# One more semaphore wait ahead of each scatter of expert outputs in a fused attention and mixture-of-experts kernel

## The edit

Before the scatter of tile i, GpSimd now also waits until TensorE has finished the second layer of tile i + 1 in its bank. The last tile has no such wait. No other line changes.

```diff
                         if i == 0:
                             gp.wait_ge(s_yi, 1)
                         read(gp, ("y", i))
+                        if i + 1 < NT:
+
+                            filled(gp, ("y", i + 1))
                         gp.indirect_dma_start(YD, bass.IndirectOffsetOnAxis(YI[:, i:i + 1], 0), YS[:, i % YRING, :], None)\
                           .then_inc(s_y[i % YRING], 16)
```

## The computation

```python
xn = layernorm(x)
s = attention(xn)                          # 16 heads of 8, causal, layer norm, projection
# second branch:
h2 = rmsnorm(xn2, ln2_w)                   # xn2 = xn + gated attention @ Wo + bo
top1 = argmax(h2 @ Wr + br)                # one of 8 experts for each token
u = h2 @ W1[top1] + b1[top1]               # 128 -> 512
act = u[..., :256] * sigmoid(u[..., 256:])
y = act @ W2[top1] + b2[top1]              # 256 -> 128
g = silu(xn2 + y)
out = x + s * g
```

## The kernel as it stood

| what | before |
|---|---|
| median of 3 runs | 802.71 us (802.42 to 803.16) |
| profiled execution | 803.12 us, span 801.4 us |
| busy: TensorE, VectorE, ScalarE, GpSimd | 725.6, 557.1, 579.4, 184.3 us |
| granted clock of TensorE, mean | 0.991 |
| scatters of expert outputs (L774) | 23, mean 982 ns, started from 700.3 to 776.3 us |
| GpSimd's idle time just before them | 54.2 us, released by VectorE's eviction (L1466) |
| VectorE's wait for the loaded outputs (L1533) | 7.1 us in 3 waits, longest 5.6 |

### Profiler output for the unedited kernel

How to read it: one execution, slowest core, us unless ns; L and a number is a source line. 1 busy time by engine, 2 the same in 40 slices (tenths; PEclk the granted TensorE clock), 3 DMA queues, 4 the chain that set the end, 5 groups by cost and what they waited for, 6 DMA issues and landing times.

```text
span 801.4 us, 28722 instructions
## 1 busy us (share of the span) xinstructions
PE 725.6 (91%) x12293; PEld 333.9 (42%) x12293; DVE 557.1 (70%) x1488; ACT 579.4 (72%) x682; POOL 184.3 (23%) x356
## 2 busy tenths in 40 slices
PE   1388999999999999999999999989999899999994
PEld 1233343434444444443434444443443334556652
DVE  6977345887887777767688788677877677344426
ACT  1177887787777887888777878766667677877772
POOL 4363113101121103110311031010310435225241
PEclk9999999999999999999999999999999999999997
DMA  4222342042030002000300021000000043254413
GB/s 123 61 64 63 124 139 83 2 78 74 6 119 3 3 2 77 4 3 2 110 13 3 3 73 49 2 3 2 3 3 2 28 154 91 59 158 139 155 38 91
DMA packets 33956, 44.29 MB, mean 55 GB/s; under 512 B 6582, under 2 KB 26422, under 8 KB 33830
## 3 DMA queue, kind: packets, MB, share of 16 engines
q1 hardware_dynamic: 32438, 39.62, 16.7%
q0 software_dynamic: 1248, 2.57, 0.9%
q10 hardware_dynamic: 144, 0.27, 0.2%
HBM read 31.88 MB, written 10.24 MB: 53 GB/s over the span
## 4 chain that ended last, share of the span: by engine, by line
PE 70%; DVE 17%; ACT 6%; issue 6%; DMA 1%; POOL 0%; POOLq 0%; DVEq 0%; ACTq 0%
PE PS L1008 25%; PE PS L986 22%; PE PS L956 14%; PE PS L915 7%; ACT PR L889 5%; DVE MP L1312 5%; DVE PS L1309 2%; PE PS L1018 1%; DVE KA L1233 1%; DVE OT L1332 1%; DMA XN<-in_x 1%; ACT FC L876 0%; DVE KA L1195 0%; DVE QA L1213 0%; PE PS L1105 0%
## 5 line engine op out<-in xcount | busy, mean ns | idle before, releaser
L889 ACT ACTIVATE PR<-PS 128x1024 f32<-128x1024 f32 (+1 forms) x576 | 531.3, 976 | 119.8 <-PE PS L986 116.8
L986 PE MATMUL PS<-QA,KA 74*32 74x512 bf16 (+3 forms) x5120 | 334.6, 350 | 10.5 <-ACT PR L889 9.3
L1312 DVE TENSOR_REDUCE MP<-PS 128x1 f32<-128x512 f32 x384 | 255.0, 689 | 75.7 <-PE PS L956 74.5
L1008 PE MATMUL PS<-PR,VA 128*18 128x512 f32 (+3 forms) x2560 | 288.0, 530 | 1.5 <-POOL PR L711 1.1
L956 PE MATMUL PS<-KA,QA 72*32 72x512 bf16 (+3 forms) x2560 | 229.2, 350 | 13.8 <-DVE MP L1312 7.5
L711 POOL TENSOR_SCALAR_AFFINE_SELECT PR<-PR 128x256 f32<-128x256 f32 x256 | 102.4, 417 | 445.3 <-ACT PR L889 440.5
L986 PEld LDWEIGHTS PS<-QA,KA 74*32 74x32 bf16 x5120 | 129.2, 97 | 166.5 <-ACT PR L889 72.5
L1309 DVE CUSTOM_DVE_ANT_0 PS<-PS,CON 128x128 f32<-128x128 f32 (+3 forms) x256 | 124.0, 503 | 44.9 <-PE PS L956 42.0
L956 PEld LDWEIGHTS PS<-KA,QA 72*32 72x32 bf16 x2560 | 69.5, 94 | 136.5 <-DVE MP L1312 54.9
L1008 PEld LDWEIGHTS PS<-PR,VA 128*18 128x18 f32 x2560 | 73.1, 99 | 50.6 <-issue 13.7
L1309 DVE DVE_READ_ACCUMULATOR2_ANT MP<- 128x1 f32 x256 | 36.2, 141 | 0.0
(11 more groups left out here) (170 smaller groups left out, 381.0 us busy)
## 6 DMA issues: line engine op xcount, KB each, us to landing
QA<-q_parts SPq DMA_DIRECT2D x96, 96.0 KB
QA<-in_W SPq DMA_DIRECT2D x16, 450.0 KB, 3.4
KA<-k_parts SPq DMA_DIRECT2D x48, 96.0 KB
KA<-in_W SPq DMA_DIRECT2D x7, 450.0 KB
q_parts<-QA SPq DMA_DIRECT2D x4, 384.0 KB, 2.6
q_parts<-KA SPq DMA_DIRECT2D x4, 384.0 KB, 3.7
expert_tokens<-ZERO SPq DMA_DIRECT2D x1, 1483.5 KB, 10.7
QA<-expert_tokens SPq DMA_DIRECT2D x5, 258.0 KB, 5.2
```

The lines of the kernel that those rows point to most:

```text
L889: act.activation(PR[:, (2 * n + p) % RING, :, 0:w], PS[:, 2 * p:2 * p + 2, 0:w], ACT.Exp)\
L986: last = pe.matmul(PS[r:r + STRIP, hh, start:start + CH - q0], KA[0:ROWS, b, kb // BPC, 0 if ffn else hh, key:key + STRIP], QA[0:ROWS, b, ...
L1008: last = pe.matmul(PS[STRIP * hh:STRIP * hh + 2 * VW, 6, q0:CH], VA[:, slot % 2, kb, hh, VW * (1 - place):VW * (3 - place)], PR[:, (2 * n ...
L1312: dve.reduce_max(top, bank, AX).then_inc(s_mr, 1)
```

## Measured

The edit hardly moved the run time (-0.32%).

| | before | after |
|---|---|---|
| median | 802.41 us (31 runs) | 799.46 us (30 runs) |
| ratio | | 0.9968 (95% interval 0.9961 to 0.9975) |
| profiled execution, span | 803.12 us, 801.4 us | 798.39 us, 796.7 us |
| first gate activation (tanh) of the 23 expert tiles to the last | 78.5 us | 73.6 us |
| last gate activation to the end | 30.8 us | 32.3 us |

The change takes 3 us off. The two profiled executions differ by 4.7 us, of which 1.3 us arose before the first gate activation, where no scatter of expert outputs had left yet; the expert tiles took 5.0 us less and the end 1.5 us more. The expert tiles themselves, then, became faster, against the forecast, and the end slower, as forecast.

What follows compares the result with a forecast made beforehand. The prediction took TensorE to set the pace, so the steady part loses nothing; a later start of 0.3 and landing of 0.4 us at the end add 0.7 us to 802.7, giving 803.4 us, range 802.4 to 804.7.

Steps and rivals of the forecast that it cites:

- The steady part: Expert tiles before the end: TensorE sets the pace and nothing on it waits for a scatter, so nothing is lost.
- 3.6 us a step: In the expert tiles, TensorE sets the pace, with one scatter of expert outputs leaving GpSimd every 3.6 us.
- The room behind the scatters on GpSimd: Causal masks queue behind scatters on GpSimd but are used two steps later: a delay of some 3 us fits.
- The end: Last scatter: starts 0.3 us later, lands 0.4 us later, nearly one for one to the kernel's end: 0.7 us.

## Afterwards

### Why the prediction was wrong: the scatter was not off the path

The prediction was 803.4 us with a range of 802.4 to 804.7; the time was 799.46 us. Its steps, one by one:

- **The steady part, put at nothing: TensorE sets the pace at 3.6 us a step and nothing on TensorE waits for a scatter, so moving the scatters neither costs nor gains.** This is the step that failed. No wait of TensorE is for a scatter, true, but the scatter delayed a signal that ScalarE waited for. In 12 of 23 expert tiles the signal that the first layer is done came 0.13 to 0.82 us behind the layer's end, in place of 0.04 to 0.05, by 7.5 us in sum; in eleven of them the layer had ended 0.57 to 1.34 us after the start of a scatter. The gate's activations wait for that signal, and the next first layer for the gate. A plain step, one in which TensorE has no extra transposes, takes 3.04 us where no signal is late, and took 3.6 us with a late one. With the change, the scatter starts when TensorE is in the value products, 1.8 us or more ahead of the end of the first layer in all but one step (1.6 there), no first-layer signal is late, and plain steps take 3.04 us. From the first gate activation to the last it went from 78.5 to 73.6 us.
- **The phase is the cause and not lateness as such.** Scatters at least as late, but mostly put back beside the first layer, gave eight late signals and 804.4 us (1.0024 of the time before), with 77.6 us from the first gate activation to the last. Plain transfers of the same bytes at the old time, which leave out putting the rows at their tokens' places, gave no late signal, 72.7 us for that stretch and 795.5 us in all (0.9905), and adding the wait to them brought nothing (0.9912). The wait before only the 13 scatters that are followed by a plain step gave 0.9972, before only the nine others 1.0024. What in the indirect transfer delays the signal is not shown.
- **Reading "3.6 us a step" as TensorE's pace.** TensorE was shown busy 91%, and its busy time is counted between modelled ends, so a stopped product looks like work. Two rows of the kernel before told otherwise: an activation of the gate that waited 0.74 us for "issue", for nothing that the profile shows, and second-layer products that took 0.89 us where a step with extra transposes had them in 0.64.
- **The room behind the scatters on GpSimd.** The prediction looked at the causal masks alone and gave them room, which holds: no wait of TensorE for a mask shows in the expert tiles of the kernel after. It left out the small powers that GpSimd computes for the norms. Where the power of a layer norm queues behind a later scatter, VectorE waited for it and the next gate was late; these waits went from 0.9 us in one to 5.3 us in four. In the timeline after, with VectorE's wait of 1.31 us,

```profile
755.16 0.96 POOL L777 DMA_INDIRECT expert_outputs<-FC,YI  x1 [2.08 <-PE PS L918]
756.15 1.04 POOL L661 TENSOR_TENSOR ST<-ST,MHALF 128x4 f32<-128x4 f32 x1
757.23 1.12 DVE L1505 TENSOR_SCALAR KA<-AOA,MV,ST 128x128 f32<-128x128 f32 x4 [1.31 <-POOL ST L661]
758.26 0.42 DVE L1453 TENSOR_TENSOR FC<-PS,QA 128x256 f32<-128x256 f32 x1
```

  the step took 4.16 us. With plain transfers at the old time, the same step took 3.76. Of the 7.5 us of delay, then, the stretch of the expert tiles lost 5.8 where plain transfers removed all of it at the old time (78.5 to 72.7 us), so the rest seems not to have been on the loop; and it lost 5.0 with the change, which makes such steps longer.
- **The end, put at 0.3 us for a later start and 0.4 us for a later landing, nearly one for one to the end.** The mechanism was right and both sizes too small. The last scatter started 1.03 us later behind the last second layer (2.06 against 1.03). The scatter before it starts 0.80 us after TensorE's end, where the prediction had about 0.25; it takes 0.96, and the last one follows another 0.30 us behind, which the prediction had left out. The last scatter landed in 2.89 us against 2.25. Together 1.67 us, and the end of the span, from the same point, came 1.4 us later. The kernel with the wait before only the 13 scatters, which has this same end, shows it too (1.6 us); the one with the wait before only the nine, which keeps the old end, doesn't.
- **The clock** does not explain the gain: in the expert tiles, 700 to 776 us, the granted clock was 1.00 in both kernels, 2.4 GHz, and the mean of the profiled run was lower after (0.971) than before (0.991).

The sum in numbers of the two profiled executions: 5.0 us less in the expert tiles, 1.5 more at the end, so 3.4 less with the rounding undone, against 2.95 us between the medians. The other 1.3 us of the profiled difference arose ahead of the stretch that the change touches.

On reading the scatter's row: the Trainium skill, "Perfetto Trace Analysis", section "DMA Instruction — SWDGE (GPSIMD)", says that the end shown for such an instruction is the end of descriptor generation, not of the transfer. The trace agrees: the row lasts 0.96 us, the first packets of the scatter in the quiet steps start 1.53 us after its start, and the landing takes 2.2 us or more. The eleven late signals of the kernel before come 1.4 to 1.5 us after the start, ahead of these packets, which points to getting the transfer going and not to moving its bytes. The Trainium skill, "SBUF — State Buffer", section "Who interferes with whom", has as its single rule that only the port pair shared by VectorE and GpSimd causes contention. VectorE ran nothing while the signal at 770.54 us was late, so that lock is not what delayed it. What inside the indirect transfer does is open: descriptor count, descriptor format and the reading of the row numbers were not varied. It is open too why some signals in the same phase were on time, and whether the product or only its signal is held.

### What to carry to other kernels

An instruction that nobody waits for can still set the pace by its phase: look at what the engines on the tight loop do in the microsecond after it starts. Where an engine waits for "issue" at a fixed distance after another engine's indirect transfer, move the transfer to a phase in which no signal of the loop falls due, or make it a plain one. Keep such transfers evenly spaced: behind two that started 1.3 to 1.5 us apart, a signal was over 1.1 us late.

### What the runs showed of the hardware

- Behind an indirect transfer issued from GpSimd, completion signals of TensorE came late. In the six kernels with scatters (before, with the change, four variants), all 51 signals of the expert layers' products whose modelled end fell 0.06 to 1.36 us after the start of the last scatter were late, by 0.13 to 1.35 us; all 193 that ended 1.37 us or more after it came 0.01 to 0.06 us behind the end. Of the 35 that ended from 0.57 us on, 31 came 1.3 to 1.6 us after the scatter's start, the others up to 1.8.
- It is not a hold of all that TensorE signals. Nine groups of transposes that ended 0.58 to 0.74 us after a scatter's start were signalled 0.01 us later, and of the value products that ended at + 0.94 us some were signalled at + 0.98 and others at + 1.27 to 1.36 us. The scatters of the sorted tokens, earlier in the kernel, show both too: an end at + 0.74 with its update at + 1.34 us, and an end at + 0.82 with its update at + 0.85 us.
- Signals of ScalarE and VectorE weren't delayed: in the kernel before, all 20 of ScalarE and all 14 of VectorE whose end fell 0.57 to 1.36 us after a scatter's start had their update 0.01 us after the end.
- A plain transfer of the same 64 KB from the same queue took 0.54 us in place of 0.96 us of GpSimd and delayed no signal of the first layers. The kernel with them took 0.9905 of the time before.
- A second wait ahead of the transfer made its start later than the wait asks: with the change GpSimd started it 0.74 us after TensorE's signal, where with one wait it started 0.28 us after the end of VectorE's eviction. The first scatter of the kernel before has two waits as well and started 0.76 us after that end.
